# A routed expert layer: second layer as products of fp16 halves, weights read through register addresses

**Trace summary.** How to read it: one execution, slowest core, us unless ns; L and a number is a source line. 1 busy time by engine, 2 the same in 40 slices (tenths; PEclk the granted TensorE clock), 3 DMA queues, 4 the chain that set the end, 5 groups by cost and what they waited for, 6 DMA issues and landing times.

```text
span 219.0 us, 5102 instructions
## 1 busy us (share of the span) xinstructions
PE 168.0 (77%) x1347; PEld 122.7 (56%) x1347; DVE 146.1 (67%) x603; ACT 112.5 (51%) x297; POOL 124.4 (57%) x169
## 2 busy tenths in 40 slices
PE   0542736677589999999408999999999999998700
PEld 0211634554254555444208999999999999984300
DVE  2999999999985635994306765666666667530392
ACT  2280533567335643545102777777777777765200
POOL 3435268665568867787730266566556556664250
PEclk9999995589979999999955999999999999999965
DMA  6939990010022210123113222222222222000863
GB/s 198 348 95 290 371 366 31 24 30 24 1 63 73 73 50 27 49 64 108 61 40 69 51 70 62 60 68 60 60 72 48 63 61 60 26 26 12 279 196 96
DMA packets 22409, 20.97 MB, mean 96 GB/s; under 512 B 3039, under 2 KB 17635, under 8 KB 22395
## 3 DMA queue, kind: packets, MB, share of 16 engines
q1 hardware_dynamic: 19680, 15.81, 23.8%
q0 software_dynamic: 2272, 4.24, 5.9%
q10 hardware_dynamic: 442, 0.76, 1.0%
HBM read 13.85 MB, written 6.35 MB: 92 GB/s over the span
## 4 chain that ended last, share of the span: by engine, by line
PE 42%; POOL 21%; issue 13%; DVE 13%; DMA 7%; SPq 1%; ACT 0%; DVEq 0%; POOLq 0%
POOL expert_rows L404 12%; PE psY L1194 10%; PE psG L1194 9%; POOL gd L369 3%; DMA w_raw<-expert_results 3%; PE psU L1181 2%; PE psU L1179 2%; PE psU L1180 2%; PE psY L1091 2%; POOL rstd L375 2%; POOL rows L380 2%; DVE stats L650 1%; PE psY L1191 1%; PE psG L1191 1%; DMA fst<-in_first 1%
## 5 line engine op out<-in xcount | busy, mean ns | idle before, releaser
L457 POOL DMA_INDIRECT expert_results<-pq,to_row x39 | 39.5, 1014 | 34.3 <-DVE tags L942 13.8
L404 POOL DMA_INDIRECT expert_rows<-rows,pos x32 | 34.4, 1074 | 10.5 <-issue 8.5
L525 ACT ACTIVATE hs<-psU,par 128x512 f32<-128x512 f32 x32 | 21.8, 687 | 22.8 <-PE psU L1079 22.8
L586 ACT ACTIVATE hs<-psU,b_now 128x128 f32<-128x128 f32 x80 | 22.8, 368 | 16.4 <-PE psU L1181 16.4
L948 DVE COPY gs<-w1hl 128x1024 f16 x39 | 17.6, 450 | 9.9 <-issue 9.9
L1194 PE MATMUL psY<-gd,hs 128*128 128x128 f32 x160 | 23.2, 288 | 0.0
L1091 PE MATMUL psY<-hs,w_raw 128*128 128x512 f32 x42 | 22.0, 614 | 0.0
L1194 PE MATMUL psG<-gd,hs 128*128 128x128 f32 x152 | 22.0, 288 | 0.0
L1194 PEld LDWEIGHTS psY<-gd,hs 128*128 128x128 f32 x160 | 19.4, 191 | 1.3
L1194 PEld LDWEIGHTS psG<-gd,hs 128*128 128x128 f32 x152 | 18.4, 191 | 1.3
L940 DVE COPY xgT<-psT 128x256 f16<-128x256 f16 x20 | 5.8, 291 | 17.8 <-PE psT L1165 17.8
(11 more groups left out here) (210 smaller groups left out, 464.9 us busy)
## 6 DMA issues: line engine op xcount, KB each, us to landing
w_raw<-in_w SPq DMA_DIRECT2D x20, 256.0 KB, 6.8
xg<-expert_rows SPq DMA_DIRECT2D x39, 65.0 KB, 1.8
mtab<-modulation SPq DMA_DIRECT2D x8, 256.0 KB, 5.8
x_sb<-in_x SPq DMA_DIRECT2D x4, 256.0 KB, 5.5
rows<-rows SPq DMA_DIRECT2D x8, 128.0 KB, 2.2
w_raw<-expert_results SPq DMA_DIRECT2D x4, 256.0 KB, 4.9
w_raw<-expert_results SPq DMA_DIRECT2D x2, 512.0 KB, 5.2
expert_results<-pq,to_row POOLq DMA_INDIRECT x39, 2.2
```

The costliest lines, as they stand in the source:

```text
L404: g.indirect_dma_start(rows_dram, bass.IndirectOffsetOnAxis(ap=pos[:, n:n + 1], axis=0), rows[:, i, k, :], None).then_inc(s_sent, 16)
L457: g.indirect_dma_start(back_dram, bass.IndirectOffsetOnAxis(ap=to_row[:, n:n + 1], axis=0), yg[:, n, :], None, bounds_check=T * TOPK - 1, ...
L525: s.activation(hs[:, u % 4, :], sharedU[u % 2][:], ACT.Gelu, bias=p_("b1")[:, r:r + 1], scale=1.0 / WSCALE).then_inc(act_done, 1)
L586: last = s.activation(hs[:, n, ch * P:ch * P + P], routedU[n][:, ch * P:ch * P + P], ACT.Gelu, bias=b1_now[:, n, ch:ch + 1], scale=1.0 / W ...
```

**Old kernel.**

| | before |
|---|---|
| median of 3 runs | 222.45 us (220.19 to 223.59) |
| span of the profiled execution | 219.0 us |
| TensorE products, busy | 168.0 us (77%) |
| TensorE weight loads, busy | 122.7 us (56%) |
| VectorE busy | 146.1 us (67%) |
| ScalarE busy | 112.5 us (51%) |
| GpSimd busy | 124.4 us (57%) |

**Task.**

```python
gates = xf @ rW + rb
topk_vals, topk_idx = jax.lax.top_k(gates, TOP_K)
topk_probs = jax.nn.softmax(topk_vals, axis=-1)
w = jnp.sum(topk_probs[:, :, None] * onehot, axis=1)
h = _gelu(jnp.einsum('td,edh->eth', xf, W1) + b1[:, None, :])
y = jnp.einsum('eth,ehd->etd', h, W2) + b2[:, None, :]
moe = jnp.einsum('te,etd->td', w, y)
return (shared + moe).reshape(B, L, D)
```

**Modification.** The w2 weights of the eight experts are scaled and split into two fp16 halves, once, by ScalarE and VectorE, ahead of the routed tiles. Per tile, VectorE no longer copies w1, w2 and b2; it splits the hidden values into two fp16 halves. The second layer becomes three fp16 products per 128 hidden rows. TensorE reads the experts' numbers into its own registers and addresses both layers' weights and b2 through them. The scale is taken out again through the gate's weight.

```diff
+            def second_high(e):
+                act.wait_ge(s_w[NS + e], 32)
+                s.activation(w2hl[:, e, 0:H], w2_raw[:, NS + e, :], ACT.Copy, scale=WSCALE).then_inc(w2hi_done, 1)
...
                 if from_tile(t, k, UNROLL):
-                    act.wait_ge(r_down, t + (k + 1 - UNROLL))
+                    act.wait_ge(r_split, t + (k + 1 - UNROLL))
...
-                step(ts(wgt[:, 0, i4], wgt[:, 1, i4], 1.0, None, ALU.add))
+                step(ts(wgt[:, 0, i4], wgt[:, 1, i4], 1.0, WSCALE, ALU.add, ALU.mult))
...
+            def second_low(e):
+                dve.wait_ge(w2hi_done, e + 1)
+                stt(w2hl[:, e, H:2 * H], w2_raw[:, NS + e, :], WSCALE, w2hl[:, e, 0:H], ALU.mult, ALU.subtract).then_inc(w2lo_done, 1)
...
-            def take_first(t, k, e):
+            def take_bias(t, k, e):
                 n = k % UNROLL
-                if from_tile(t, k, 2):
-                    dve.wait_ge(r_up, t + (k - 1))
-                v.tensor_copy(w1_now[:, n % 2, :], w1hl[:, bass.ds(e, 1), :]).then_inc(r_first, 1)
                 if from_tile(t, k, UNROLL):
                     dve.wait_ge(r_act, t + (k + 1 - UNROLL))
                 v.tensor_copy(b1_now[:, n, :], p_("b1")[:, bass.ds(e * HC + NS * HC, HC)]).then_inc(r_bias, 1)
 
-            def take_second(t, k, e):
+            def split_hidden(t, k):
                 n = k % UNROLL
-                if from_tile(t, k, 2):
-                    dve.wait_ge(r_down, t + (k - 1))
-                v.tensor_copy(b2_now[:, n, :], b2s[:, bass.ds(e * D, D)])
-                v.tensor_copy(w2_now[:, n % 2, :], w2_raw[:, bass.ds(e + NS, 1), :]).then_inc(r_second, 1)
+                dve.wait_ge(r_act, t + (k + 1))
+                if from_tile(t, k, UNROLL):
+                    dve.wait_ge(r_down, t + (k + 1 - UNROLL))
+                v.tensor_copy(hs_h[:, n, :], hs[:, n, :]).then_inc(r_high, 1)
+                dve.wait_ge(r_high, t + (k + 1))
+                tt(hs_l[:, n, :], hs[:, n, :], hs_h[:, n, :], ALU.subtract).then_inc(r_split, 1)
...
                 for ch in range(HC):
                     o = routedU[n][:, ch * P:ch * P + P]
-                    high, low = w1_now[:, n % 2, ch * P:ch * P + P], w1_now[:, n % 2, H + ch * P:H + ch * P + P]
+                    high, low = w1_all[:, bass.ds(e * (2 * H) + ch * P, P)], w1_all[:, bass.ds(e * (2 * H) + (H + ch * P), P)]
                     mm(o, high, xgT[:, n, 0, :], start=True, stop=False)
...
-                mm(o, unscale16[:], b2_now[:, n, :], start=True, stop=False)
+                mm(o, ones16[0:2, :], b2s[:, bass.ds(e * D, D)], start=True, stop=False)
                 for ch in range(HC):
                     c128 = slice(ch * P, ch * P + P)
-                    last = mm(o, hs[:, n, c128], w2_now[:, n % 2, c128], start=False, stop=ch == HC - 1)
+                    high, low = w2_all[:, bass.ds(e * (2 * H) + ch * P, P)], w2_all[:, bass.ds(e * (2 * H) + (H + ch * P), P)]
+                    mm(o, hs_h[:, n, c128], high, start=False, stop=False)
+                    mm(o, hs_h[:, n, c128], low, start=False, stop=False)
+                    last = mm(o, hs_l[:, n, c128], high, start=False, stop=ch == HC - 1)
                 last.then_inc(r_down, 1)
...
+            def experts_from(t):
+                return load(mybir.EngineType.PE, expert_i[0:1, bass.ds(t, UNROLL + 2)], UNROLL + 2, NE - 1)
...
-            tile_steps(pe, routed)
+            pe.wait_ge(tiles_done, 1)
+            pe.wait_ge(wlo_done, NE)
+            pe.wait_ge(w2lo_done, NE)
+            pe.wait_ge(b2_done, 1)
+            tile_steps(pe, routed, experts_from)
```

More of the change, by code:

```diff
@@ L111, in program @@
         rw_h, rw_l, rb_h, rb_l = sb("rw_h", [P, NE], F16), sb("rw_l", [P, NE], F16), sb("rb_h", [1, NE], F16), sb("rb_l", [1, NE], F16)
-        empty, unscale16 = sb("empty", [P, ROW], I32), sb("unscale16", [2, P], F16)
+        empty = sb("empty", [P, ROW], I32)
         euler, half_pow = sb("euler", [P, NT]), sb("half_pow", [P, 2 + NT])
@@ L145, in program @@
         tile_f, tile_i = sb("tile_f", [1, 2, ENTRIES]), sb("tile_i", [1, ENTRIES], I32)
-        expert_i = sb("expert_i", [1, ENTRIES + 2], I32)
+        expert_i = sb("expert_i", [1, ENTRIES + 3], I32)
         end_f, end_i = sb("end_f", [1, NE]), sb("end_i", [1, NE], I32)
@@ L154, in program @@
         yg = pq[:].rearrange("p s k t -> p (s k t)")[:, 0:UNROLL * D].rearrange("p (n d) -> p n d", n=UNROLL)
-        w1_now = gs[:].rearrange("p s k t -> p (s k t)").bitcast(F16).rearrange("p (n h) -> p n h", n=2)
-        w2_now = gd[:].rearrange("p s k t -> p s (k t)")
-        b1_now, b2_now = sb("b1_now", [P, UNROLL, HC]), sb("b2_now", [2, UNROLL, D], F16)
+        w2hl = sb("w2hl", [P, NE, 2 * H], F16)
+        hs_h = gs[:].rearrange("p s k t -> p (s k t)").bitcast(F16).rearrange("p (n h) -> p n h", n=UNROLL)
+        hs_l = gd[:].rearrange("p s k t -> p (s k t)").bitcast(F16).rearrange("p (n h) -> p n h", n=UNROLL)
+        b1_now = sb("b1_now", [P, UNROLL, HC])
         back = w1_raw[:].rearrange("p e h -> p (e h)")[:, 0:NT * TOPK * D].rearrange("p (i k d) -> p i k d", i=NT, k=TOPK)
@@ L188, in program @@
         whi_done, wlo_done, b2_done = sem("whi_done"), sem("wlo_done"), sem("b2_done")
+        w2hi_done, w2lo_done = sem("w2hi_done"), sem("w2lo_done")
         swhi_done, swlo_done, rw_done = sem("swhi_done"), sem("swlo_done"), sem("rw_done")
@@ L198, in program @@
         s_yg = [sem(f"s_yg{n}") for n in range(UNROLL)]
-        r_turned, r_num, r_xgT, r_up, r_act, r_down, r_y, r_row, r_seen, r_first, r_bias, r_second = (
+        r_turned, r_num, r_xgT, r_up, r_act, r_down, r_y, r_row, r_seen, r_bias, r_high, r_split = (
             sem(n) for n in ("r_turned", "r_num", "r_xgT", "r_up", "r_act", "r_down", "r_y", "r_row", "r_seen",
-                             "r_first", "r_bias", "r_second"))
+                             "r_bias", "r_high", "r_split"))
         fin_last = sem("fin_last")
@@ L349, in _ @@
             g.tensor_tensor(ssm[:, 10:12], ssm[:, 9:10].to_broadcast([P, 2]), half_pow[:, 0:2], ALU.pow).then_inc(mod_pow, 1)
-            g.memset(unscale16[:], 1.0 / WSCALE)
             g.memset(ones_b[:], 1.0)
@@ L570, in _ @@
                         shared_out(j)
+            second_k = 0
             for u in range(FRONT_UNITS, BEFORE):
@@ L574, in _ @@
                     shared_out(j)
+                if second_k < NE:
+                    second_high(second_k)
+                    second_k += 1
             shared_out(len(JOBS) - 2)
@@ L837, in tiles @@
                 step(ts(tile_f[:, 1, :], tile_f[:, 1, :], float(NE * RG), None, ALU.min))
-                v.memset(expert_i[:, 0:ENTRIES + 2:ENTRIES + 1], 0)
-                v.tensor_copy(expert_i[:, 1:ENTRIES + 1], tile_f[:, 0, :])
+                v.memset(expert_i[:, 0:2], 0)
+                v.memset(expert_i[:, ENTRIES + 2:ENTRIES + 3], 0)
+                v.tensor_copy(expert_i[:, 2:ENTRIES + 2], tile_f[:, 0, :])
                 v.tensor_copy(tile_i[:], tile_f[:, 1, :]).then_inc(tiles_done, 1)
@@ L925, in _ @@
             bias_halves()
-            for u in range(UNITS_G + BACK_LAG, BEFORE + 2):
+            for e in range(NE):
+                second_low(e)
+                if e == NE // 2:
+                    shared_base(1)
+            for u in range(2 * UNITS_G + BACK_LAG, BEFORE + 2):
                 if (j := job_behind(u, BACK_LAG)) is not None:
@@ L931, in _ @@
             dve.wait_ge(tiles_done, 1)
-            dve.wait_ge(wlo_done, NE)
-            dve.wait_ge(b2_done, 1)
             def copy_turned(t, k):
@@ L951, in take_first @@
                 v.tensor_copy(b1_now[:, n, :], p_("b1")[:, bass.ds(e * HC + NS * HC, HC)]).then_inc(r_bias, 1)
-            def take_second(t, k, e):
+            def split_hidden(t, k):
                 n = k % UNROLL
-                if from_tile(t, k, 2):
-                    dve.wait_ge(r_down, t + (k - 1))
-                v.tensor_copy(b2_now[:, n, :], b2s[:, bass.ds(e * D, D)])
-                v.tensor_copy(w2_now[:, n % 2, :], w2_raw[:, bass.ds(e + NS, 1), :]).then_inc(r_second, 1)
+                dve.wait_ge(r_act, t + (k + 1))
[4 more added lines that the diff above has]
+                tt(hs_l[:, n, :], hs[:, n, :], hs_h[:, n, :], ALU.subtract).then_inc(r_split, 1)
             def routed(t, k, experts):
                 if inside(t, k + 1):
-                    take_first(t, k + 1, experts[k + 2])
+                    take_bias(t, k + 1, experts[k + 2])
                     copy_turned(t, k + 1)
@@ L967, in routed @@
                 if inside(t, k - 1):
-                    take_second(t, k - 1, experts[k])
+                    split_hidden(t, k - 1)
             def experts_from(t):
-                return load(mybir.EngineType.DVE, expert_i[0:1, bass.ds(t, UNROLL + 2)], UNROLL + 2, NE - 1)
-            take_first(0, 0, experts_from(0)[1])
```

(30 more changed lines are left out.)

**Outcome.** Run time went up by 16.5%.

| | before | after |
|---|---|---|
| median, all runs | 222.29 us | 257.88 us |
| ratio, 95% interval | | 1.165 (1.159 to 1.170) |
| span of the profiled execution | 219.0 us | 257.4 us |
| one pass of four routed tiles | 8.10 us | 11.82 us |
| first transpose of a routed tile | 115.68 us | 118.35 us |

A pass is the distance between two rows of the same line in successive turns of the loop. 39 tiles are 9.75 passes, and 9.75 x (11.82 - 8.10) = 36.3 us; with the 2.67 us by which the tiles start later this is 39.0 us, against 38.4 us between the spans. So the loss lies in the routed tiles, but for a small part ahead of them.

A forecast was written before the change was run, and what follows sets the result against it. TensorE's instruction stream was to replace its array as the bound: 1.46 us plus up to 0.8 us of register instructions and the pause, about 2.5 us a tile, 18 us more over 39 tiles, hence 240 us, between 209 and 272.

The forecast's parts named there:

- the 18 us forecast: Over the 39 routed tiles: 0.45 us more per tile, 39 x 0.45 = 18 us more in all.
- TensorE's instruction stream may replace the array as the bound: Routed tiles: some 24 operands per tile need register-computed addresses, beside 54 loads and products; a tile takes about 2.5 us.
- 0.03 us for each of some 24 to 30 register instructions: Routed tiles, TensorE: estimated price of computing addresses, adding as much as 0.8 us to 1.46 us a tile.
- the term of 0.8 us a tile: Routed tiles, TensorE: the most that 24 to 30 register instructions at 0.03 us each were to add.
- The 54 loads and products, set at 0.027 us each: Routed tiles, TensorE's stream: existing loads and products come every 0.027 us, 54 x 0.027 = 1.46 us a tile.
- The pause adds 0.25 us a tile: Routed tiles: TensorE takes over VectorE's 1.02 us idle time per four tiles, spent reading expert numbers, 0.25 us a tile.
- The added work before the stretch fits: Ahead of the routed tiles: eight products of 0.62 us fit into VectorE's 5.97 us wait for TensorE before 106.72 us.
- If addresses are computed while the array works, 213 us: Strongest opposite case, routed tiles: about 1.8 us a tile, 9 us earlier end; faster by over 2% had chance 0.38.
- VectorE stays under 2 us: Inside a routed tile: VectorE loses 0.43 + 0.42 + 0.17 us of copies, gets 0.42 us copy and 0.69 us subtraction.

**Why the direction came out right and the size was half of what was measured.**

The prediction was 240 us, between 209 and 272; 257.9 us were measured, and the loss of 35.6 us is twice the 18 us forecast.

**The main cause.** TensorE computes 17 addresses per tile with register instructions, and its instruction stream, not its array, now sets the tile. When the four chunks of each layer all read the first chunk's weights, which takes away 12 of the 17 and leaves everything else of the change in place, the kernel took 220.96 us instead of 257.88. When only the second layer did so, which takes away 6, it took 232.64. That reading one place makes the difference is ruled out: with a constant place for each chunk it took 219.63 us. The loss in the tiles is made of two parts: 2.62 instead of 2.03 us for a tile, and 1.33 us at the start of each pass of four, while the stream reads the next expert numbers.

**"TensorE's instruction stream may replace the array as the bound": right.** The prediction argued from two facts before the change: fp16 products that already start every 0.055 us, and VectorE's pause of 1.02 us once per four tiles, when it reads the experts' numbers. The runs show both at work. That register operands as such are slow was ruled out: with all 25 of them kept and 5 addresses per tile the loss was gone. In the stretch with TensorE busy throughout, fp16 products of 128 columns start 0.055 to 0.056 us apart. The Trainium skill, "TensorE: Matmul & The Clock Gate", section "Wait — 56ns, not 53.3ns?", has 55.8 ns for this spacing at full clock, and the trace agrees; it names about 25 ns as the shortest start-to-start, so at 128 columns the array leaves some 30 ns per product for other instructions, by an estimate from that page; no run here shows that shortest spacing.

**"0.03 us for each of some 24 to 30 register instructions": the step that failed.** There are fewer, 17, and each is dearer. Two of these instructions are recorded with 0.032 and 0.046 us, but between 17 and 11 per tile each was worth 0.096 us of the pass, pauses left out. So the term of 0.8 us a tile was about 17 x 0.096 = 1.6 us. The two wrong factors, count and price, only partly made up for each other. The forecast had the stream at 0.8 + 1.46 = 2.26 us a tile; it is 2.62. This alone is 39 x 0.36 = 14 us of the 18 that are missing. (The forecast's own tile, with the pause 2.51 us against 2.03, makes 19 us over 39 tiles and not 18.) The 54 loads and products, set at 0.027 us each, were priced by the array's pace, which is no measure of the stream; 2.62 - 17 x 0.096 leaves at most about 1.0 us for them and the waits, not 1.46, by an estimate. How the price of a register instruction divides into fetching it and waiting for its result stays open.

**"The pause adds 0.25 us a tile": right in kind, somewhat small, and its condition was missed.** It is 1.33 us per pass, 0.33 a tile. But it isn't a fixed cost: with constant weight addresses and the numbers still read, the kernel took 222.2 us, only 2.6 above the run in which TensorE reads no numbers either. TensorE then works off queued products during the 0.83 us of reading. The pause grows with the address instructions, which use up that lead: it was 0.24 us with 5 of them per tile, 0.87 with 11 and 1.33 with 17.

**"The added work before the stretch fits": wrong, 2.7 us.** VectorE had 5.97 us to spare, but while it splits w2, one of GpSimd's indirect sends takes 4.01 us in place of 1.00, and those sends are the path to the first tile. The same length, 4.01 to 4.02 us, stands in all six kernels with the split of w2, and the two without it, the kernel before and the one with only the first layer changed, have 1.00 and 1.01 us for that send. A like row stood in the trace of before as well: a send of 3.21 us at 94.35 us, beside the same kind of VectorE operation on w1. The Trainium skill, "SBUF — State Buffer", section "SBUF: two separate sides", says that while a VectorE operation runs in a mode that takes two ports, GpSimd is shut out of the pair that the two share and can't write the descriptors of its DMA. Whether the split ran in such a mode no run here shows, and the trace agrees with the rule only in part: the held sends end after the splits, but a send of 0.96 us beside the last of the eight splits of w2 wasn't held. So the cause is open, and no run took the split away by itself with the rest kept.

**"If addresses are computed while the array works, 213 us": the condition doesn't hold for this kernel, and it would not have been enough.** With fp32 products in the second layer it nearly holds: 8 addresses per tile cost 0.41 us a pass. With fp16 products it doesn't. Even with no address at all on TensorE the kernel took 219.6 us, since VectorE, with 1.4 to 1.5 us of work a tile and 1.55 us of pause per pass, is the next bound; that pause was 1.02 us before. "VectorE stays under 2 us" was true, at 1.87 in that run with its pause, and that was above the array's 1.70. Only when VectorE read no numbers either, which leaves the kernel without its routing, did the shorter second layer come out: a pass of 6.79 us, and 214.7 us.

**What to carry to other kernels.**

Shortening an engine's products shortens the time in which its instruction stream can hide anything; count the register and load instructions per product before making the products small, and price them by a run, as their recorded length is not their cost. Computing an address costs the engine that does it: here 17 on TensorE, the bound engine, cost more than the VectorE copies they replaced, which had been off the path. And spare time on VectorE need not be free while GpSimd issues indirect DMAs on the path: look at the length of the sends beside such an operation in the trace of before.

**What the runs showed of the hardware that wasn't expected.**

- A register instruction on TensorE recorded with 0.046 or 0.032 us was worth about 0.1 us where the stream was the bound (a pass fell by 2.31 us for 24 of them, pauses left out).
- Reading expert numbers into registers took, in the changed kernel, 0.83 us on TensorE, 1.41 us on VectorE and 0.30 us on SyncE, where four numbers and not six are read. On VectorE it had been 0.81 us in the kernel before; why it grew is open. The Trainium skill, "DMA: Bandwidth & Descriptors", section "Latency and other measured facts", gives a floor of about 600 ns for such a load; SyncE's 0.30 us lies below it.
- One indirect send on GpSimd grew from 1.00 to 4.01 us beside five of VectorE's two-input operations, 3.08 us in all, while a later one beside the last of the same operations took 0.96 us.
- With the granted clock at 0.86 in one pass and 1.00 in the next, the pass stayed at 11.8 us: where the stream was the bound, a brief fall of the array's clock cost nothing that can be seen.
